# A DLRM tower on one core: ids spread by a matmul and copied to SBUF, one-hot blocks compared with a scalar per partition, and the tile loop in series

## The chip, the cores and the metric

The kernel runs on one core of a Trainium2 chip. The metric is device time in microseconds. TensorE multiplies into PSUM, ScalarE (ACT) and VectorE (DVE) move PSUM to SBUF and do elementwise work, GpSimd (POOL) issues the indirect gathers, SyncE (SP) the plain loads.

## What is computed

For 512 samples, 26 ids pick one row of 128 numbers from each of 26 tables. Together with the dense row that makes 27 fields; all their pairwise dot products, the dense row twice, and three layers give one number:

```
e = stack([tbl_f[ids[:, f]] for f in range(26)], axis=1)            # 512 x 26 x 128
combined = concatenate([dense[:, None, :], e], axis=1)              # 27 fields
inter = einsum('bfd,bgd->bfg', combined, combined)[:, iu, ju]       # 351 pairs
h = concatenate([dense, inter, dense], axis=1)
h = maximum(h @ W_top1 + b_top1, 0)                                 # 512
h = maximum(h @ W_top2 + b_top2, 0)                                 # 256
y = h @ W_top3
```

## The kernel before

**Two ways to fetch rows.** Seven tables of 1000 rows (`ONEHOT`) are looked up by products: row numbers are compared with the ids, and the one-hot blocks (8 of 125 x 512 per table) are multiplied with the table, split in `high` (rounded to fp32r, ScalarE) and `low` (the rest, VectorE), 16 matmuls per table (line 340). The other 19 fields are gathered by GpSimd, in six groups per tile (line 276), and transposed on TensorE (line 317). Row buffers exist twice, so the gathers of tile t wait for the transposes of tile t-2.

**First phase.** SyncE broadcasts the ids of each table over 128 partitions (`idw`, line 234) ahead of each table's load; ScalarE converts them to f16 (`idh`); VectorE compares them with `row_h` in two instructions (line 683), one into `staged` (bf16), which ScalarE widens to `onehot`, one into `onehot` directly; `low` is one instruction (line 701). The rows found go to `CT` for tile 0 and to `found` for the others, from which ScalarE copies eight fields per tile (`fixed_fields`). The six groups of tile 0 are transposed between the look-ups of tables 4 to 6. GpSimd fills `ident` (line 259), which TensorE's 11 warm-up products wait for, and clears `Z` before its first gather.

**Tiles.** Four tiles of 128 samples; `CT` holds 27 fields of a sample side by side (padded to 32), two buffers. A product set (line 363, 8 matmuls, each of 4 samples against themselves) leaves 32 samples' products in PSUM; a tile has four sets, in two PSUM buffers. ScalarE copies 14 columns per sample to `MG` (`base_columns`, four copies a set), VectorE merges 13 more over them under a mask (`merge`, line 656). Set r waits for the merge of set r-2. `move` then carries `MG` to `Z` in 16 copies per engine and tile (ScalarE L491, VectorE L644), in two parts. Layer 1 (lines 370, 377) multiplies `Z` and the dense rows, 40 records of 128 columns a tile (each fp32 matmul has two), layer 2 (line 403) 16, layer 3 (line 411) 4.

**Order.** The tile loop on each engine is written out by hand. In tile t TensorE does sets 0 and 1, layer 1 blocks 0 and 1 of tile t-1, set 2, layer 1 blocks 2 and 3 of tile t-1, set 3, layer 2 of tile t-1, with the transposes of tile t+1 between; tile 2's layer 1 comes before tile 3's products, its layer 2 among them. ScalarE and VectorE follow the same shift. ScalarE's order in a tile is base 0, base 1, move 0, base 2, ..., base 3, move 1.

## Time and profile before

| | us |
|---|---|
| median of 3 runs | 138.65 (138.22 to 139.34) |
| the profiled execution | 138.98 |
| its span, first to last instruction | 137.2 |
| busy: TensorE / VectorE / ScalarE / GpSimd | 107.4 / 82.2 / 89.7 / 88.4 |
| granted TensorE clock, mean | 0.925 |

The span is 1.8 us shorter than the execution's own time. A busy share is an average over parts of the kernel with different limits; where the time goes is read from the chain and from the timeline.

### The profile page before, as it was taken

How to read it: one execution, taken by the hardware profiler on the slowest of the kernel's cores; microseconds unless marked ns; L12 is line 12 of the kernel's file. 1: busy time of each engine (PE TensorE's matmuls, PEld its weight loads, DVE VectorE, ACT ScalarE, POOL GpSimd, SP SyncE). 2: the span in 40 equal slices, each digit the busy share in tenths (PEclk: the TensorE clock that was granted, in tenths of full speed). 3: DMA queues.
4: the chain of work that ended last, by engine and by line, in shares of the span. 5: the costliest groups of instructions: out<-in, count | busy, mean ns of one | idle time of the engine just before them, and what ended most of it. 6: DMA issues, size and time to landing. Idle time of an engine off the chain costs nothing.

```text
span 137.2 us, 2139 instructions
## 1 busy us (share of the span) xinstructions
PE 107.4 (78%) x710; PEld 95.2 (69%) x710; DVE 82.2 (60%) x183; ACT 89.7 (65%) x216; POOL 88.4 (64%) x90
## 2 busy tenths in 40 slices
PE   2937999892997926947559960978999789997694
PEld 2915788581785816946559960967999679996691
DVE  5097999996669520268238982075796733388411
ACT  7495999917988822245499992359598843498311
POOL 6888898988788878777777877787778760000000
PEclk9995599999599995599999999599999999999999
DMA  2899999999742462112212221222122210000000
GB/s 56 215 247 241 235 225 224 201 226 241 173 113 50 99 157 57 50 45 57 57 45 55 57 55 41 62 57 56 39 60 61 57 39 19 0 7 0 0 0 1
DMA packets 8114, 12.63 MB, mean 92 GB/s; under 512 B 3484, under 2 KB 4508, under 8 KB 8103
## 3 DMA queue, kind: packets, MB, share of 16 engines
q1 hardware_dynamic: 5671, 7.51, 23.9%
q0 software_dynamic: 2432, 4.99, 14.6%
q8 instruction: 5, 0.08, 0.3%
q14 instruction: 6, 0.05, 0.1%
HBM read 12.49 MB, written 0.00 MB: 91 GB/s over the span
## 4 chain that ended last, share of the span: by engine, by line
POOL 48%; PE 24%; issue 13%; ACT 9%; DVE 2%; DMA 2%; POOLq 0%
POOL rows L276 46%; PE pS L363 8%; PE pS L377 7%; ACT Z L491 6%; PE pS L403 3%; PE pT L317 2%; DVE MG L656 2%; DMA rows<-in_tbl_dram,ids_sb 2%; PE pS L370 1%; PE pT L377 1%; PE pS L411 1%; ACT MG L491 1%; ACT h L533 1%; POOL ident L259 1%; POOL Z L267 1%
## 5 line engine op out<-in xcount | busy, mean ns | idle before, releaser
L276 POOL DMA_INDIRECT rows<-in_tbl_dram,ids_sb x76 | 85.3, 1123 | 23.0 <-issue 22.4
L656 DVE COPY_PREDICATED MG<-mask,pS 32x104 f32<-32x104 int32 x64 | 17.9, 279 | 29.1 <-ACT MG L491 28.1
L363 PE MATMUL pS<-CT 128*123 128x108 f32 x256 | 33.1, 291 | 2.4 <-DVE MG L656 1.4
L363 PEld LDWEIGHTS pS<-CT 128*123 128x123 f32 x256 | 32.1, 208 | 3.2 <-DVE MG L656 1.8
L317 PE MATMUL pT<-ident,rows 128*128 128x128 f32 x76 | 13.3, 294 | 13.7 <-DMA rows<-in_tbl_dram,ids_sb 13.7
L491 ACT COPY MG<-pS 32x112 f32<-32x112 f32 x64 | 15.5, 243 | 12.0 <-PE pS L363 11.0
L491 ACT COPY CT<-pT 128x512 f32<-128x512 f32 (+1 forms) x12 | 11.0, 914 | 15.1 <-PE pT L317 14.7
L340 PE MATMUL pS<-onehot,high 125*128 125x512 f32 x56 | 17.4, 453 | 4.5 <-ACT onehot L491 3.1
L317 PEld LDWEIGHTS pT<-ident,rows 128*128 128x128 f32 x76 | 9.2, 150 | 15.9 <-DMA rows<-in_tbl_dram,ids_sb 15.5
L491 ACT COPY Z<-MG 32x64 f32<-32x64 f32 (+3 forms) x64 | 18.6, 291 | 1.4 <-DVE MG L656 0.3
L340 PEld LDWEIGHTS pS<-onehot,high 125*128 125x128 f32 x56 | 11.4, 214 | 7.9 <-ACT onehot L491 4.0
L377 PE MATMUL pS<-Z,w1z 128*128 128x128 f32 x112 | 15.0, 277 | 2.0 <-ACT Z L491 2.0
L340 PE MATMUL pS<-onehot,low 125*128 125x512 f32 x56 | 15.9, 433 | 0.0
L377 PEld LDWEIGHTS pS<-Z,w1z 128*128 128x128 f32 x112 | 13.6, 192 | 2.4 <-DVE Z L639 2.1
L491 ACT CAST onehot<-staged 125x2048 fp32r<-125x2048 bf16 (+1 forms) x7 | 14.6, 2085 | 0.0
L683 DVE TENSOR_TENSOR onehot<-row_h,idh 125x2048 fp32r<-125x2048 f16 (+1 forms) x7 | 14.4, 2056 | 0.2 <-PE pS L340 0.2
L340 PEld LDWEIGHTS pS<-onehot,low 125*128 125x128 f32 x56 | 12.3, 219 | 3.0
L639 DVE COPY CT<-pT 128x384 f32<-128x384 f32 (+2 forms) x12 | 10.0, 836 | 6.5 <-PE pT L317 4.9
L644 DVE TENSOR_TENSOR Z<-MG 32x64 f32<-32x64 f32 (+1 forms) x48 | 12.2, 255 | 0.7
L683 DVE TENSOR_TENSOR staged<-row_h,idh 125x2048 bf16<-125x2048 f16 (+1 forms) x7 | 9.3, 1336 | 4.8 <-ACT idh L491 4.8
L701 DVE TENSOR_TENSOR low<-tab,high 125x1024 fp32r<-125x1024 f32 x7 | 8.6, 1226 | 2.3 <-ACT high L491 2.3
L491 ACT CAST high<-tab 125x1024 fp32r<-125x1024 f32 x7 | 7.3, 1048 | 1.9 <-DMA tab<-in_tbl_dram 1.9
(47 smaller groups left out, 88.3 us busy)
## 6 DMA issues: line engine op xcount, KB each, us to landing
tab<-in_tbl_dram SPq DMA_DIRECT2D x7, 480.0 KB
idw<-in_ids_by_table_dram SPq DMA_DIRECT2D x7, 256.0 KB, 11.3
rows<-in_tbl_dram,ids_sb POOLq DMA_INDIRECT x76, 2.6
w1x<-in_W_top_dram SPq DMA_DIRECT2D x2, 256.0 KB
w_sb<-in_W_top_dram SPq DMA_DIRECT2D x1, 512.0 KB, 4.8
w1z<-in_W_top_dram SPq DMA_DIRECT2D x14, 26.0 KB
dense_sb<-in_r_dense_output_dram SPq DMA_DIRECT2D x1, 256.0 KB, 6.6
w1z<-in_W_top_dram SPq DMA_DIRECT2D x16, 4.0 KB
```

What stands on the lines that cost most here:

```text
L276: pool.indirect_dma_start(out=rows[t % 2][:, PLACE[f], :], out_offset=None, in_=tables[f - 1][:, :], in_offset=bass.IndirectOffsetOnAxis(a ...
L317: last = nc.tensor.transpose(pT[i % 2][:, n, :], rows[t % 2][:, PLACE[f], :], ident[:, :])
L340: last = nc.tensor.matmul(bank, part[:, odd, k * DIM:(k + 1) * DIM], onehot[:, odd, k, :], start=(part is high and k == STAGED[odd]), stop ...
L363: last = nc.tensor.matmul(pG[r % 2][0:GRAM_ROWS, q, 0:QUADS * FIELDS].rearrange("p (s f) -> p s f", s=QUADS), CT[t % 2][:, :, :].rearrange ...
L377: last = nc.tensor.matmul(layer1_block(t, m), w1z[:, k, m * P:(m + 1) * P], Z[t % 2][:, k, :], start=False, stop=(k == KZ - 1))
L403: last = nc.tensor.matmul(pH[m][:, 2, :], w2_sb[:, k, m * P:(m + 1) * P], h1[t % 2][:, k, :], start=(k == 0), stop=(k == M1 - 1))
L491: return nc.scalar.copy(dst, src)
L639: return nc.vector.tensor_copy(dst, src)
L644: return nc.vector.tensor_tensor(dst, src, src, ALU.max)
L656: last = nc.vector.copy_predicated(out_cols, keep, table_columns(r, s, 0, SHIFT))
L683: return nc.vector.tensor_tensor(out, row_h[:, ks, :], idh[:, i % IDW, None, :].to_broadcast([PT, ks.stop - ks.start, BATCH]), ALU.is_equal)
L701: nc.vector.tensor_tensor(low[:, i % 2, :], tab[:, i, :], high[:, i % 2, :].bitcast(fp32), ALU.subtract).then_inc(low_ready, 1)
```

## The change

- **Ids.** SyncE loads all ids once (`idt`, 26 x 512), ScalarE rounds them to fp32r (`idr`). Per table one matmul spreads one row of ids over 125 partitions (`spread_ids`), ScalarE copies it from PSUM to SBUF (`idb`). The `idw` broadcasts, `idh`, `row_h`, `staged` and the widening go. The seven tables are loaded without a wait between; the first-layer weight pieces follow.
- **One-hot.** VectorE makes each of the 8 blocks by one tensor_scalar (512 elements, fp32 in, fp32r out) with a scalar per partition; `low` is made in 4 parts.
- **Found rows.** One copy per table puts them into `CT` for all four tiles; `found` goes. `CT` holds all 512 samples, in an order in which sample s*32+q of a tile stands at q*4+s. Tile 0's six groups are copied by ScalarE, from table 2 on.
- **Layouts.** `MG` is [P, 14, 32] instead of [P, 32, 14]: the 14 columns of a sample are now 128 bytes apart, its samples side by side. `Z` is [P, 4, 4, 32]: runs of 16 samples side by side are read and written.
- **Order.** A tile runs in series: sets 0 to 3, two transpose groups of the next tile, layer 1, layer 2, layer 3 of the same tile, with the other transposes between. The loop over look-ups is unrolled, warm-up is 8 products instead of 11, `Z` is cleared by VectorE.

The core of the diff (of the new order only the new lines stand here; before.py's is told above):

```diff
-        MG = sb("MG", [P, P // QUADS, BLOCKS])
+        MG = sb("MG", [P, BLOCKS, PQ])
-        Z = [sb(f"Z{i}", [P, KZ, P]) for i in range(2)]
+        Z = [sb(f"Z{i}", [P, QUADS, KZ, PQ]) for i in range(2)]
...
+            sp.dma_start(idt[:, :], ids_by_table[:, :]).then_inc(idt_in, 16)
+            load_table(0)
+            sp.dma_start(dense_sb[:, :, :], dense.rearrange("(t p) d -> p t d", p=P)).then_inc(dense_in, 16)
+            for i in range(1, NOH):
+                load_table(i)
             sp.dma_start(w1x[:, 0, :], w1[0:DIM, :]).then_inc(wx_in, 16)
             sp.dma_start(w1x[:, 1, :], w1[DIM + PAIRS:2 * DIM + PAIRS, :]).then_inc(wx_in, 16)
-            load_w1z(pieces[EARLY:])
+            sp.wait_ge(w1z_zero, 1)
...
-            for i in range(2):
-                pool.memset(Z[i][:, :, :], 0.0).then_inc(z_zero, 1)
...
+            return MG[of_quadrant(s), 0:n, r * PER_SET:(r + 1) * PER_SET].rearrange("p b q -> p q b")
         def move_merged(copy, samples, t, part, done):
+            q0 = part * PER_MOVE
             for s in samples:
                 for j in range(QUADS):
-                    n = (BLOCKS - j + QUADS - 1) // QUADS
-                    q0 = part * PER_MOVE
-                    b = q0 * QUADS + s
-                    src = MG[used_rows(s), q0:q0 + PER_MOVE, j:j + QUADS * (n - 1) + 1:QUADS]
-                    dst = Z[t % 2][PAD * j:PAD * j + src.shape[0], 0:n, b:b + QUADS * (PER_MOVE - 1) + 1:QUADS]
-                    last = copy(dst.rearrange("p k q -> p q k"), src)
+                    n = min(KZ, BLOCKS - KZ * j)
+                    dst = Z[t % 2][PAD * j:PAD * j + FIELDS, s, 0:n, q0:q0 + PER_MOVE]
+                    last = copy(dst, MG[of_quadrant(s), KZ * j:KZ * j + n, q0:q0 + PER_MOVE])
...
+            def spread_ids(i):
+                if i >= 2:
+                    pe.wait_ge(idb_ready, i - 1)
+                f = ONEHOT[i]
+                nc.tensor.matmul(pI[i % 2][0:PT, :], pick[:, f - 1:f].to_broadcast([TABLES, PT]), idr[:, :],
+                                 start=True, stop=True).then_inc(spread, 1)
+            def look_up(i):
+                if i >= 2:
+                    pe.wait_ge(found_ready, i - 1)
+                pe.wait_ge(high_ready, i + 1)
+                for half in range(2):
+                    pe.wait_ge(onehot_ready, 2 * i + half + 1)
+                    for k in range(half * KT // 2, (half + 1) * KT // 2):
+                        nc.tensor.matmul(pF[i % 2], high[:, i % 2, k * DIM:(k + 1) * DIM], onehot[:, i % 2, k, :],
+                                         start=(k == 0), stop=False)
+                pe.wait_ge(low_ready, i + 1)
+                for k in range(KT):
+                    last = nc.tensor.matmul(pF[i % 2], low[:, i % 2, k * DIM:(k + 1) * DIM], onehot[:, i % 2, k, :],
+                                            start=False, stop=(k == KT - 1))
                 last.then_inc(found_ps, 1)
...
+            pe.wait_ge(found_ready, NOH)
+            pe.wait_ge(x_field, 1)
+            for t in range(TILES):
+                pe.wait_ge(ct_pad, t + 1)
+                wait_evacuated(t, NG - 2)
+                wait_evacuated(t, NG - 1)
+                for r in range(SETS):
+                    product_set(t, r)
+                transposes(t + 1, 0)
+                transposes(t + 1, 1)
+                if t == 0:
+                    pe.wait_ge(wz_in, 16 * len(pieces))
+                    pe.wait_ge(w1s_ready, 1)
+                if t:
+                    pe.wait_ge(y_ready, t)
+                for m in range(M1):
+                    layer1_dense(t, m)
+                    layer1_pairs(t, m)
+                transposes(t + 1, 2)
+                if t == 0:
+                    pe.wait_ge(w2_in, 16)
+                    pe.wait_ge(small_in, 16 * SMALL)
+                layer2(t)
+                transposes(t + 1, 3)
+                layer3(t)
+                transposes(t + 1, 4)
+                transposes(t + 1, 5)
+            t = TILES - 1
             pe.wait_ge(merged, 2 * (SETS * TILES - 1))
             for m in range(M1):
+                layer1_dense(t, m)
+            for m in range(M1):
+                layer1_pairs(t, m)
+            pe.wait_ge(y_ready, t)
+            layer2(t)
+            layer3(t)
...
+            def rows_found(i):
+                act.wait_ge(found_ps, i + 1)
+                f = ONEHOT[i]
+                copy(all_columns(f), by_quadrant(pF[i % 2])).then_inc(found_ready, 1)
+            def ids_spread(i):
+                act.wait_ge(spread, i + 1)
+                if i >= 2:
+                    act.wait_ge(onehot_ready, 2 * (i - 1))
+                copy(idb[:, i % 2, :], pI[i % 2][0:PT, :]).then_inc(idb_ready, 1)
...
+            act.wait_ge(ident_ready, 1)
+            copy(pick[:, :], ident[0:TABLES, 0:TABLES]).then_inc(pick_ready, 1)
+            act.wait_ge(idt_in, 16)
+            copy(idr[:, :], idt[:, :]).then_inc(idr_ready, 1)
+            ids_spread(0)
+            act.wait_ge(zero_ready, 1)
+            copy(w1z[:, :, :], zero[:, None, :].to_broadcast([P, KZ, HID1])).then_inc(w1z_zero, 1)
+            for i in range(NOH):
...
                 base_columns(t, 0)
                 base_columns(t, 1)
+                base_columns(t, 2)
                 move(t, 0)
+                base_columns(t, 3)
                 if t == TILES - 1:
                     break
+                move(t, 1)
                 group(t + 1, 1)
+                hidden1(t)
+                hidden2(t)
+                group(t + 1, 3)
+                group(t + 1, 5)
+            t = TILES - 1
+            move(t, 1)
+            hidden1(t)
+            hidden2(t)
...
+            copy(row_f[:, :], row_i[:, :]).then_inc(row_f_ready, 1)
+            for i in range(2):
+                nc.vector.memset(Z[i][:, :, :, :], 0.0).then_inc(z_zero, 1)
+            pad(0)
+            dve.wait_ge(row_f_ready, 1)
             for i in range(NOH):
+                dve.wait_ge(idb_ready, i + 1)
                 if i >= 2:
                     dve.wait_ge(found_ps, i - 1)
+                for half in range(2):
+                    for k in range(half * KT // 2, (half + 1) * KT // 2):
+                        last = nc.vector.tensor_scalar(onehot[:, i % 2, k, :], idb[:, i % 2, :], row_f[:, k:k + 1], None,
+                                                       ALU.is_equal)
+                    last.then_inc(onehot_ready, 1)
                 dve.wait_ge(tab_in[i], 32)
                 dve.wait_ge(high_ready, i + 1)
+                n = KT * DIM // LOW_PARTS
+                for part in range(LOW_PARTS):
+                    cols = slice(part * n, (part + 1) * n)
+                    last = nc.vector.tensor_tensor(low[:, i % 2, cols], tab[:, i, cols], high[:, i % 2, cols].bitcast(fp32),
+                                                   ALU.subtract)
+                last.then_inc(low_ready, 1)
...
                 merge(t, 0)
                 merge(t, 1)
+                merge(t, 2)
                 move(t, 0)
                 merge(t, 3)
+                move(t, 1)
                 if t == TILES - 1:
                     break
+                group(t + 1, 0)
+                if t + 2 < TILES:
+                    pad(t + 2)
+                hidden1(t)
+                group(t + 1, 2)
+                hidden2(t)
+                result(t)
+                group(t + 1, 4)
+            t = TILES - 1
+            hidden1(t)
+            hidden2(t)
+            result(t)
```

## Rows read from the trace of the kernel before

**Rows 1.** The page, part 4: the chain that ended last, share of the span by line.

```profile
POOL rows L276 46%; PE pS L363 8%; PE pS L377 7%; ACT Z L491 6%; PE pS L403 3%; PE pT L317 2%; DVE MG L656 2%; DMA rows<-in_tbl_dram,ids_sb 2%; PE pS L370 1%; PE pT L377 1%; PE pS L411 1%; ACT MG L491 1%; ACT h L533 1%; POOL ident L259 1%; POOL Z L267 1%
```

**Rows 2.** The view of line 276, the gathers: durations, and issue to landing.

```profile
L276 POOL DMA_INDIRECT rows<-in_tbl_dram,ids_sb x76: 940/944/2234, 4.3 to 111.6; - x76
...
DMA to landing us min/median/max: 2.4/2.6/9.3
```

**Rows 3.** Timeline (start, duration, instruction, idle before): first products of tiles 0 and 3.

```profile
53.45 5.84 PE L363 MATMUL pS<-CT 128*123 128x108 f32 x32
...
115.91 7.37 PE L363 MATMUL pS<-CT 128*123 128x108 f32 x64
```

**Rows 4.** Timeline, TensorE: look-ups at low and full clock, and one layer 1 block.

```profile
14.83 3.09 PE L340 MATMUL pS<-onehot,low 125*128 125x512 f32 x8
...
27.90 2.00 PE L340 MATMUL pS<-onehot,low 125*128 125x512 f32 x8
...
128.99 1.06 PE L377 MATMUL pT<-Z,w1z 128*128 128x128 f32 x8
```

**Rows 5.** Groups by line and shape: busy us, mean ns, idle before.

```profile
L656 DVE COPY_PREDICATED MG<-mask,pS 32x104 f32<-32x104 int32 x48 | 13.2, 276 | 28.8 <-ACT MG L491 28.1
L491 ACT COPY MG<-pS 32x112 f32<-32x112 f32 x48 | 11.6, 242 | 11.8 <-PE pS L363 11.0
...
L701 DVE TENSOR_TENSOR low<-tab,high 125x1024 fp32r<-125x1024 f32 x7 | 8.6, 1226 | 2.3 <-ACT high L491 2.3
L491 ACT COPY CT<-pT 128x512 f32<-128x512 f32 x8 | 8.5, 1062 | 10.0 <-PE pT L317 9.6 <-issue 0.3
...
L491 ACT CAST high<-tab 125x1024 fp32r<-125x1024 f32 x7 | 7.3, 1048 | 1.9 <-DMA tab<-in_tbl_dram 1.9
L644 DVE TENSOR_TENSOR Z<-MG 32x64 f32<-32x64 f32 x24 | 6.4, 267 | 0.4
...
L683 DVE TENSOR_TENSOR staged<-row_h,idh 125x2048 bf16<-125x2048 f16 x4 | 4.9, 1222 | 3.7 <-ACT idh L491 3.7
L491 ACT COPY Z<-MG 32x64 f32<-32x64 f32 x16 | 4.9, 305 | 0.9 <-DVE MG L656 0.3
...
L669 DVE TENSOR_SCALAR h<-pS,b_sb 128x128 f32<-128x128 f32 x7 | 2.2, 347 | 3.8 <-PE pT L377 1.9 <-PE pS L377 1.8
...
L491 ACT COPY xT<-pT 128x512 f32<-128x512 f32 x1 | 0.6, 577 | 0.0
```

**Rows 6.** Timeline of the first phase: GpSimd, VectorE, ScalarE.

```profile
1.31 1.07 POOL L259 TENSOR_SCALAR_AFFINE_SELECT ident<-ident 128x128 f32<-128x128 f32 x1 [0.16 <-POOL ident L257]
...
6.37 1.89 ACT L491 COPY w1z<-zero 128x2048 f32<-128x2048 f32 x1
...
12.30 1.48 DVE L683 TENSOR_TENSOR staged<-row_h,idh 125x2560 bf16<-125x2560 f16 x1
12.37 2.23 POOL L276 DMA_INDIRECT rows<-in_tbl_dram,ids_sb  x1 [0.30 <-issue]
...
44.62 0.94 POOL L276 DMA_INDIRECT rows<-in_tbl_dram,ids_sb  x1 [0.30 <-issue]
...
45.01 0.19 DVE L707 TENSOR_SCALAR after<-behind 128x13 int32<-128x13 int32 x1
```

**Rows 7.** The page, part 2: granted clock and DMA rate in 40 slices of 3.43 us.

```profile
PEclk9995599999599995599999999599999999999999
...
GB/s 56 215 247 241 235 225 224 201 226 241 173 113 50 99 157 57 50 45 57 57 45 55 57 55 41 62 57 56 39 60 61 57 39 19 0 7 0 0 0 1
```

**Rows 8.** Timeline, TensorE: two transposes after an idle stretch.

```profile
66.62 0.44 PE L317 MATMUL pT<-ident,rows 128*128 128x128 f32 x2 [2.12 <-DMA rows<-in_tbl_dram,ids_sb]
...
85.50 1.11 PE L317 MATMUL pT<-ident,rows 128*128 128x128 f32 x4 [4.25 <-DMA rows<-in_tbl_dram,ids_sb]
```

**Rows 9.** Windows: from:to, length, TensorE busy (records), granted clock, DMA share, GB/s.

```profile
85.00:86.00 1.00, 0.50 (x3) 0.72 0.21 53
...
88.00:89.00 1.00, 1.00 (x8) 0.57 0.33 82
```

More of the change, by code:

```diff
@@ L135, in dlrm_tower @@
         pY = pH[0][0:1, 3, :]
+        pI = [pS[:, 4 + i, :] for i in range(2)]
+        pF = [pS[:, i, :] for i in range(2)]
         last_blocks = [pS[:, 0, 0:P], pT[0][:, 0, :], pS[:, 1, 0:P], pT[1][:, 0, :]]
@@ L198, in dlrm_tower @@
         out_done = sem("out_done")
-        SMALL = 3
-        WZ = 2 * SHIFT + sum(KZ - (g + 1) // QUADS for g in range(SHIFT))
+        pieces = weight_pieces()
         block = ctx.enter_context(nc.Block())
@@ L241, in _ @@
+            for i in range(1, NOH):
+                load_table(i)
             sp.dma_start(w1x[:, 0, :], w1[0:DIM, :]).then_inc(wx_in, 16)
             sp.dma_start(w1x[:, 1, :], w1[DIM + PAIRS:2 * DIM + PAIRS, :]).then_inc(wx_in, 16)
-            load_w1z(pieces[EARLY:])
+            sp.wait_ge(w1z_zero, 1)
+            for b, f, parts, n, row in pieces:
+                p0, k = PAD * (b // KZ) + f, b % KZ
+                src = w1[row:row + parts * n, :]
+                if n == 1:
+                    sp.dma_start(w1z[p0:p0 + parts, k, :], src).then_inc(wz_in, 16)
+                else:
+                    sp.dma_start(w1z[p0:p0 + 1, k:k + n, :], src.rearrange("(o n) h -> o n h", o=1)).then_inc(wz_in, 16)
@@ L345, in _ @@
-            with pe.Fori(0, LOOPED // 2) as pair:
-                for odd in range(2):
-                    look_up(2 * pair + odd, odd, pS[:, odd::2, :][:, bass.ds(pair, 1), :].rearrange("p i b -> p (i b)"))
-            pe.wait_ge(xT_ready, 1)
-            for i in range(LOOPED, NOH):
-                for g in FIRST_GROUPS.get(i, ()):
-                    transposes(0, g)
-                if i >= BANKS:
-                    pe.wait_ge(found_ready, i - 1)
-                look_up(i, i % 2, found_bank(i))
+            def spread_ids(i):
[4 more added lines that the diff above has]
+                                 start=True, stop=True).then_inc(spread, 1)
@@ new lines, in _ @@
+            for _ in range(WARM_UP):
+                nc.tensor.matmul(pT[0][:, 0, :], ident[:, :], ident[:, :], start=True, stop=True)
+            pe.wait_ge(pick_ready, 1)
+            pe.wait_ge(idr_ready, 1)
+            spread_ids(0)
+            spread_ids(1)
+            pe.wait_ge(dense_in, 16)
+            for t in range(TILES):
+                last = nc.tensor.transpose(pT[1][:, t, :], dense_sb[:, t, :], ident[:, :])
+            last.then_inc(xT_ps, 1)
+            for i in range(NOH):
+                if i in FIRST_GROUPS:
+                    pe.wait_ge(xT_ready, 1)
+                for g in FIRST_GROUPS.get(i, ()):
+                    transposes(0, g)
+                look_up(i)
+                if i + 2 < NOH:
+                    spread_ids(i + 2)
@@ L579, in _ @@
                     act.wait_ge(xT_ready, 1)
-                    fixed_field(0, 0, xT)
+                    copy(all_columns(0), by_quadrant(xT[:, :])).then_inc(x_field, 1)
+                if i >= 1:
+                    rows_found(i - 1)
                 for g in FIRST_GROUPS.get(i, ()):
-                    if g % 2:
-                        group(0, g)
-            rows_found(NOH - 2)
-            fixed_field(1, 0, xT)
-            act.wait_ge(found_ready, NOH - 1)
-            for i, f in enumerate(ONEHOT[:-1]):
-                fixed_field(1, f, found[:, i, :])
+                    group(0, g)
@@ L699, in _ @@
                 dve.wait_ge(tab_in[i], 32)
                 dve.wait_ge(high_ready, i + 1)
-                nc.vector.tensor_tensor(low[:, i % 2, :], tab[:, i, :], high[:, i % 2, :].bitcast(fp32),
-                                        ALU.subtract).then_inc(low_ready, 1)
-                for g in FIRST_GROUPS.get(i, ()):
-                    if g % 2 == 0:
-                        group(0, g)
+                n = KT * DIM // LOW_PARTS
[3 more added lines that the diff above has]
+                                                   ALU.subtract)
```

396 lines of the change are left out of this document (95 added, 301 removed).

## The prediction

> **What bounds the kernel now.** I read the page's chain first: the gathers issued by GpSimd (L276) are 46% of it, TensorE 24% [rows 1]. One gather takes 0.94 us, 0.3 us lies before the next, and its rows land 2.6 us after its start [rows 2]; so 19 gathers, one tile's worth, take about 23.7 us. Then I cut the span with the timeline: the products of tile 0 start at 53.45 us, those of tile 3 at 115.91 [rows 3], the span ends at 137.2. So there are three parts: a first phase (look-ups) of 53.5 us, three tiles in 62.5 us (20.8 each; the last gather, started at 111.6 [rows 2], lands at 114.2, just ahead of tile 3's products), and a tail of 21.3 us for the last tile. The gathers set the middle part because the order of work lays layer 1 of tile t-1 under the products of tile t. The change removes this overlap, and shortens the first phase. The question is which is larger.
>
> **First phase.** Removed: the seven broadcasts of ids (1.8 MB), the f16 comparisons, the widening on ScalarE and the copies to `found`. Added per table, at full clock:
> - TensorE: 16 look-up matmuls in two groups of 8, each 2.00 us as now [rows 4], one more for the spread (0.25) and the transposes of one group (0.45): 4.7 us.
> - ScalarE: `high` 1.05, `idb` as the copy to `xT` 0.58, `rows_found` and one group of tile 0, each as CT<-pT 1.06 [rows 5]: 3.8 us.
> - VectorE: no row shows such a comparison. Between 128 elements in 347 ns (a tensor_scalar with a scalar per partition, [rows 5]) and 2048 in 1222 ns (`staged`, two elements a cycle, [rows 5]) I bound it: 512 elements at two a cycle are 0.27 us plus about 0.13 of start, 0.40; at one a cycle 0.53+0.13 = 0.67. Eight take 3.3 or 5.4 us. `low` in four parts of 256 is 4 x 0.35 = 1.45 (1226 ns in one piece now). Per table 4.7 or 6.8 us. I take the first.
>
> By the Trainium skill ("VectorE: DVE Perf Modes", The perf-mode tier table) an fp32 tensor_scalar from SBUF to SBUF runs at 2x: 512/2 cycles against 512, which gives the 4.7 and not the 6.8. No row here has the fp32 form.
>
> The chain: the affine_select, now held until 2.38 us by a copy on VectorE [rows 6], ends near 1.6; 8 warm-up products (a quarter fewer) end near 5.2; two spreads, then `idb` 0 at 6.3; the w1z copy (1.89 us, [rows 6]) delays `high` 0 to 9.3. Look-up 0 runs at the low clock as now (8 matmuls in 3.09 us, [rows 4]) and ends at 15.4. Six more at 4.7 to 4.9 us (TensorE and VectorE are both full, ScalarE is not), the last transposes and `rows_found` put tile 0's products at 44; I take 45, since VectorE has under 1 us of room. The tables no longer queue behind ids: 0.5 MB at the 230 GB/s of that stretch [rows 7] is 2.2 us per table, less than 4.7, so the loads are covered. Price: 45 - 53.5 = -8.5 us.
>
> The new Z memsets on VectorE (2 x 0.6) lie ahead of `idb` 0, in its wait; GpSimd loses them (1.0 us) and starts its gathers about 1.4 us earlier. The 60 w1z loads wait for w1z_zero, near 9 us, and layer 1 asks for them near 58: there are 0.8 us for each, so I take them as hidden. A gather that meets VectorE waits for the end of what runs there; with instructions of 0.4 us that adds about as much to its 1.24 us: 1.65 to 1.7 each in this phase. Nineteen gathers must land before look-up 6 at 38.4, and so they do, at 36.
>
> **Tiles.** All of a tile now runs in series: four product sets, layer 1, layer 2, layer 3, with the next tile's transposes between. MG and Z have changed their layouts. ScalarE copies 512 elements to `xT` in 577 ns and the same number to CT, at a step of 128 bytes, in 1062 [rows 5]: 0.95 ns per element for the step. MG is now written at a step of 128 bytes: a copy of 112 elements goes from 242 ns to about 350, four from 1.02 to 1.42 us; a merge (276 ns) to about 360, four 1.5 us. Z is written in runs of 16: a move of 64 elements from 305 ns to 250 on ScalarE, 8 moves 2.0 us, and 1.9 on VectorE (267 ns each now). Lower bound for the MG writes: no step cost at all, 1.02.
>
> From the start of the sets (0): sets 0 and 1 end at 1.9 and 3.6. ScalarE copies set 0 until 3.35, VectorE's merge ends at 4.2 and lets set 2 go (to 6.0), set 3 follows to 7.75. ScalarE: set 1 to 5.1, set 2 from 6.05 to 7.5, moves to 9.5, set 3 to 10.9; VectorE's merge to 11.7, its moves to 13.6. Layer 1 starts there. It is 38 records at 0.11 us (8 in 1.06 with its fill, [rows 4]): 4.3 us. Relu of ScalarE 0.7, layer 2 1.8 (16 records at 0.11), its relu 0.4, transposes and copy of group 3 1.1, transposes and copy of group 5 0.95: 22.9 us in all.
>
> To this comes the clock. TensorE has nothing from 8.6 (two groups of transposes after set 3) to 13.6, 5 us. In the row of the granted clock there are four falls to half after idle stretches [rows 7]; in one of them TensorE had idled for 4.25 us when work came at 85.5 [rows 8]; the clock was already falling, and was back after 88.6, 3 us into the work [rows 9]. The longest of the half-clock stretches, two slices of 3.43 us near 55 us, held some 5.8 us of work. Of layer 1's 4.3 us the first 3 to 5.8 us go at 1.2 GHz instead of 2.4, which costs 1.4 to 2.6 us. I take 2.1, so a tile is 25.0 us. Price: 75 - 62.5 = +12.5 us.
>
> The Trainium skill ("SBUF — State Buffer", The SBUF "cachelines" note under The DMA port swizzle) says that accesses which cross to a new 16-byte line pay a penalty; the pair 577 and 1062 ns agrees. By the rule alone the old Z copies also paid it, and what MG loses is in part what Z gains back, as in the sum.
>
> The gathers are then no longer last: with 25 done by 44 us (1.7 us each) the remaining 51 end near 108 and land at 110, and the tile loop asks for the last at 118, so they hide. The 0.6 us pads on VectorE lie in its wait for layer 1.
>
> **Tail.** The same chain with ScalarE's slower MG copies: moves end at 13.35, 32 records of layer 1 take 3.65, relu 0.7, half of layer 2 1.05; its relu, layer 3, the copy of y and the output take 2.9 as now: 21.65. TensorE is idle from 7.75 to 10.95 and again to 13.35, where now it has layer 2 of tile 2; at half clock layer 1 loses another 1.4 us: 23.0. Price +1.7.
>
> **The sum.** -8.5 + 12.5 + 1.7 = +5.7 on the profiled execution's own 138.98 us (span 137.2): 144.7. That execution is 0.3 above the median of 138.65, so 144.5 is the forecast, 4.2% slower.
>
> **Rivals.**
> (a) Faster: the clock stays up and the MG step costs nothing. For it: an idle stretch of 2.1 us at 64.5 [rows 8] brought no fall [rows 7]. Against it: 5 us is longer than the 4.25 that did, and the CT copies show the step's cost. A tile is then 21.5 us, the gathers bound the loop (tile 3 starts at 111), the tail is 20.1: span 131, time 133. The point from which this decides is a tile of 24.0 us: 45 + 3 x 24.0 + 21 is about today's span, so 1 us per tile flips the sign.
> (b) About equal: only one of the two holds (MG at its old price, clock falls). A tile is 23.6, the tail 21.3: 45 + 70.8 + 21.3 = 137.1, time 138.7.
> (c) VectorE and GpSimd hold each other up in the first phase. The gather of 12.37 us, started during `staged`, took 2.23 us and ended 0.82 after `staged` did, and the affine_select waited for a copy [rows 6]. If a gather can't get in between the comparisons, only about 1.5 are done per table, look-ups 3 to 6 wait for their rows, and tile 0 starts some 7 us later, near 52: time 151.5. If the comparisons wait for gathers (0.94 us for one gap of 0.3 us), a table takes 12 us and the time passes 180. Against this: `after`, a tensor_scalar, ran in 0.19 us inside a gather of 0.94 us, and neither grew [rows 6].
> By the Trainium skill ("SBUF — State Buffer", Who interferes with whom) a two-port VectorE instruction and GpSimd exclude each other for a whole instruction, and the first to start wins; that is this rival. The affine_select agrees; `after` inside a gather does not, if it ran on two ports.
> (d) The comparisons run at one element a cycle: VectorE needs 6.8 us per table, tile 0 starts at 57: span 155, time 157.
>
> **Chances.** Forecast 0.50 (own range 141 to 148), (a) 0.12, (b) 0.14, (c) 0.15, (d) 0.09. From low to high: 133, 138.7, 144.5, 151.5, 157 and beyond. Leaving out most of (a), all of (d) and the worst of (c) gives 137.5 to 152. A measurement of this kernel can tell about 1% from no change: faster by over 1% 0.14, within 1% 0.13 (most of (b)), slower 0.73.
>
> **What would show it.** In the profile after: tile 0's products start at 45 us (52 or 57: (c), (d)); a comparison at about 0.4 us start to start; gathers of 0.94 to 1.5 us while the comparisons run; MG copies of 0.35 us and ScalarE Z moves of 0.25; granted clock at half at each tile's layer 1; tile starts 25 us apart; TensorE no longer waiting for `rows` ahead of tile 3. The prediction is wrong if the tile starts are 24 us or less apart, or tile 0 starts later than 50.

## The result and the profile after

The changed kernel takes 165.38 us (median of 4 runs, 164.59 to 169.96), the one before 139.0 (4 runs, 138.22 to 139.6): a ratio of 1.188 (95% interval 1.179 to 1.198), so 19% slower. The forecast was 144.5 us, range 137.5 to 152. The direction was right; the size was wrong by 21 us, outside the range. The profiled execution took 165.26 us, span 163.5. Some executions of a kernel run over 1.5% longer than its shortest (here the one of 169.96 us): the ratios leave them out, and of the profiled executions further down those of e1, e2 and e6 are such.

The page of the kernel after, parts 1, 2, 4 and 5:

```profile
span 163.5 us, 2154 instructions
...
PE 118.4 (72%) x711; PEld 102.2 (63%) x711; DVE 101.0 (62%) x247; ACT 76.1 (47%) x182; POOL 84.6 (52%) x88
...
PEclk9956999869999996599999957999975999999569
...
PE 58%; DVE 23%; ACT 12%; issue 5%; POOL 0%; POOLq 0%; DVEq 0%; ACTq 0%
DVE MG L546 16%; PE pS L347 13%; PE pS L319 10%; PE pS L334 10%; PE pS L323 9%; DVE Z L534 6%; PE pS L360 5%; ACT MG L435 4%; ACT CT L435 4%; PE pT L301 3%; PE pT L373 2%; PE pS L340 2%; PE pT L347 2%; PE pS L309 2%; ACT h L474 1%
...
L546 DVE COPY_PREDICATED MG<-mask,pS 27x104 f32<-27x104 int32 x64 | 39.4, 616 | 19.4 <-ACT MG L435 18.2
...
L435 ACT COPY MG<-pS 27x112 f32<-27x112 f32 x64 | 21.8, 340 | 20.3 <-PE pS L334 19.4
L588 DVE TENSOR_SCALAR onehot<-idb,row_f 125x512 fp32r<-125x512 f32 x56 | 23.0, 480 | 7.4 <-ACT idb L435 7.4
```

In the chain the gathers have gone from 46% [rows 1] to nothing, as foreseen. Its largest line is now one that had 2%: the merge into `MG` (L546, before L656). Part 5 says why: one merge takes 616 ns, where it took 276 [rows 5] and I had put it at about 360. The other prices held: ScalarE's `MG` copy 340 ns (I said 350), a comparison 480 ns by itself, and eight in 3.26 us in the timeline, so (3.26 - 0.48) / 7 = 0.40 from start to start (I said 0.40).

The timeline of the kernel after, first phase, tile 0, and the starts of the product sets of the other tiles:

```profile
6.21 3.26 DVE L588 TENSOR_SCALAR onehot<-idb,row_f 125x512 fp32r<-125x512 f32 x8 [3.29 <-ACT idb L435]
...
9.50 2.23 POOL L246 DMA_INDIRECT rows<-in_tbl_dram,ids_sb  x1 [0.30 <-issue]
...
31.10 0.63 PE L301 MATMUL pT<-ident,rows 128*128 128x128 f32 x4 [1.52 <-issue]
31.48 3.47 PE L319 MATMUL pS<-onehot,high 125*128 125x512 f32 x8
...
47.00 3.82 PE L334 MATMUL pS<-CT 128*128 128x108 f32 x32 [1.10 <-ACT CT L435]
...
52.52 2.04 PE L334 MATMUL pS<-CT 128*128 128x108 f32 x16 [1.70 <-DVE MG L546]
...
59.71 2.51 DVE L546 COPY_PREDICATED MG<-mask,pS 27x104 f32<-27x104 int32 x4
62.25 1.82 DVE L534 TENSOR_TENSOR Z<-MG 27x64 f32<-27x64 f32 x8
64.13 2.07 PE L347 MATMUL pS<-Z,w1z 128*128 128x128 f32 x8 [6.02 <-DVE Z L534]
66.42 1.91 PE L347 MATMUL pS<-Z,w1z 128*128 128x128 f32 x8
68.55 1.45 PE L347 MATMUL pS<-Z,w1z 128*128 128x128 f32 x8
70.07 1.06 PE L347 MATMUL pS<-Z,w1z 128*128 128x128 f32 x8
...
77.05 3.79 PE L334 MATMUL pS<-CT 128*128 128x108 f32 x32 [0.88 <-ACT CT L435]
...
107.04 3.79 PE L334 MATMUL pS<-CT 128*128 128x108 f32 x32 [0.87 <-ACT CT L435]
...
135.75 3.79 PE L334 MATMUL pS<-CT 128*128 128x108 f32 x32 [0.87 <-ACT CT L435]
```

These starts answer to [rows 3]. They cut the span as the forecast did:

| part (us) | before | predicted | after |
|---|---|---|---|
| first phase | 53.5 | 45 | 47.0 |
| tiles 0 to 2 | 62.5 | 75 | 88.75 (30.05, 29.99, 28.71) |
| tail | 21.3 | 23 | 27.75 |
| span | 137.2 | 143 | 163.5 |

So of the miss of 20.5 us, 2 are in the first phase and 18.5 between tile 0's first product and the end. In tile 0 four merges take 2.51 us (1.5 predicted), set 2 waits 1.70 us for them, and layer 1 starts 17.1 us after the sets instead of 13.6. TensorE has then waited 6.02 us, and the windows (from:to, length, busy share with records of PE, PEld, DVE, ACT, POOL, granted clock, DMA share, GB/s) show what that does to its clock:

```profile
61.00:62.00 1.00, 0.00 (x0) 0.00 (x0) 0.99 (x2) 0.95 (x5) 0.69 (x2) 1.00 0.13 33
62.00:63.00 1.00, 0.00 (x0) 0.00 (x0) 0.93 (x4) 0.94 (x5) 0.70 (x2) 0.77 0.12 33
...
68.00:69.00 1.00, 1.00 (x7) 1.00 (x7) 0.56 (x2) 0.00 (x0) 0.69 (x2) 0.50 0.23 66
69.00:70.00 1.00, 1.00 (x9) 1.00 (x9) 0.06 (x1) 0.00 (x0) 0.93 (x1) 0.81 0.23 66
```

The clock is falling from 2.4 GHz in 62:63, while TensorE has nothing, stands at 1.2 GHz in 68:69, and begins to come back only in 69:70, 5 us into layer 1: the first 8 matmuls take 2.07 us instead of 1.06.

### The profile page after: what moved, and what is told of

Same layout as the page of the kernel before. It is cut to its first block, busy times and chain, and to the rows that moved or that the text cites. A ratio compares the mean times of both kernels' runs of the same rounds, so it can differ in the third digit from the quotient of the medians.

```text
span 163.5 us, 2154 instructions
## 1 busy us (share of the span) xinstructions
PE 118.4 (72%) x711; PEld 102.2 (63%) x711; DVE 101.0 (62%) x247; ACT 76.1 (47%) x182; POOL 84.6 (52%) x88
## 4 chain that ended last, share of the span: by engine, by line
PE 58%; DVE 23%; ACT 12%; issue 5%; POOL 0%; POOLq 0%; DVEq 0%; ACTq 0%
DVE MG L546 16%; PE pS L347 13%; PE pS L319 10%; PE pS L334 10%; PE pS L323 9%; DVE Z L534 6%; PE pS L360 5%; ACT MG L435 4%; ACT CT L435 4%; PE pT L301 3%; PE pT L373 2%; PE pS L340 2%; PE pT L347 2%; PE pS L309 2%; ACT h L474 1%
## 5 line engine op out<-in xcount | busy, mean ns | idle before, releaser
L246 POOL DMA_INDIRECT rows<-in_tbl_dram,ids_sb x76 | 83.3, 1096 | 24.3 <-issue 22.6
L546 DVE COPY_PREDICATED MG<-mask,pS 27x104 f32<-27x104 int32 x64 | 39.4, 616 | 19.4 <-ACT MG L435 18.2
L334 PE MATMUL pS<-CT 128*128 128x108 f32 x256 | 31.5, 279 | 12.2 <-DVE MG L546 8.5
L347 PE MATMUL pS<-Z,w1z 128*128 128x128 f32 x112 | 23.3, 376 | 22.4 <-DVE Z L534 17.8
L334 PEld LDWEIGHTS pS<-CT 128*128 128x128 f32 x256 | 29.5, 192 | 14.6 <-DVE MG L546 9.8
L347 PEld LDWEIGHTS pS<-Z,w1z 128*128 128x128 f32 x112 | 21.5, 285 | 23.2 <-DVE Z L534 18.4
L435 ACT COPY MG<-pS 27x112 f32<-27x112 f32 x64 | 21.8, 340 | 20.3 <-PE pS L334 19.4
L588 DVE TENSOR_SCALAR onehot<-idb,row_f 125x512 fp32r<-125x512 f32 x56 | 23.0, 480 | 7.4 <-ACT idb L435 7.4
L435 ACT COPY Z<-MG 27x64 f32<-27x64 f32 x64 | 15.0, 234 | 6.7 <-DVE MG L546 6.0
L435 ACT COPY CT<-pT 128x512 f32<-128x512 f32 (+2 forms) x15 | 13.4, 908 | 2.7 <-PE pT L301 2.4
L534 DVE TENSOR_TENSOR Z<-MG 27x64 f32<-27x64 f32 (+1 forms) x48 | 10.0, 209 | 0.8
L596 DVE TENSOR_TENSOR low<-tab,high 125x256 fp32r<-125x256 f32 x28 | 10.0, 416 | 0.3 <-ACT high L435 0.3
```

The costliest lines, as they stand in the source:

```text
L246: pool.indirect_dma_start(out=rows[t % 2][:, PLACE[f], :], out_offset=None, in_=tables[f - 1][:, :], in_offset=bass.IndirectOffsetOnAxis(a ...
L334: last = nc.tensor.matmul(pG[r % 2][:, q, 0:QUADS * FIELDS].rearrange("p (s f) -> p s f", s=QUADS), four.rearrange("p s f -> p (s f)"), fo ...
L347: last = nc.tensor.matmul(layer1_block(t, m), w1z[:, k, m * P:(m + 1) * P], Z[t % 2][:, :, k, :], start=False, stop=(k == KZ - 1))
L435: return nc.scalar.copy(dst, src)
L534: return nc.vector.tensor_tensor(dst, src, src, ALU.max)
L546: last = nc.vector.copy_predicated(out_cols, keep, table_columns(r, s, 0, SHIFT))
```

## The experiments

The theory after the result: (T) the write of `MG` at a step of 128 bytes makes each merge dear, and this, in a chain without overlap, is most of the miss; the clock takes a further part. Against it stood: (R1) it is the serial order and its clock alone; (R2) the new ids path, with VectorE and GpSimd in each other's way. "Body" below is my cut for all of them: from tile 0's first product to the end of the span. It leaves out the first phase, which differs from execution to execution. Start and body are each of one profiled execution; the last column has the times of all runs, or their median:

| kernel | tile 0 starts | body | time, us |
|---|---|---|---|
| before | 53.45 | 83.8 | 139.0 |
| after | 47.00 | 116.5 | 165.38 |
| e1 old `MG` layout | 49.76 | 100.4 | 148.76, 151.99 |
| e2 merge walks by rows | 52.92 | 101.0 | 149.7, 155.7 |
| e3 pitch of 33 | 46.15 | 116.3 | 164.2 |
| e4 before + step in `MG` | 52.87 | 92.7 | 147.4, 150.6 |
| e5 all `MG` writes by rows | 50.29 | 94.4 | 146.52, 148.96 |
| e6 e1 + TensorE kept busy | 49.16 | 91.7 | 140.37, 142.74 |
| e7 e1 + compare from PSUM | 55.88 | 100.0 | 157.38, 157.77 |
| e8 e1 + before's order | 47.31 | 88.0 | 138.52 (10 runs) |
| e9 e5 + kept busy | 45.91 | 88.8 | 136.52, 138.68 |
| e10 plain copy as merge | 48.89 | 102.0 | 152.82 |
| e11 e5 + before's order | 48.75 | 86.4 | 137.33 (4 runs) |
| e12 e11 + kept busy | 47.40 | 86.6 | 135.81 (4 runs) |

The kernel before took 138.81 us beside e1 to e4, 139.2 beside e5 to e8, 139.72 beside e9 to e12.

**e1: only the old layout of `MG` back.**

```diff
-        MG = sb("MG", [P, BLOCKS, PQ])
+        MG = sb("MG", [P, PQ, BLOCKS])
...
-                    last = copy(dst, MG[of_quadrant(s), KZ * j:KZ * j + n, q0:q0 + PER_MOVE])
+                    last = copy(dst, MG[of_quadrant(s), q0:q0 + PER_MOVE, KZ * j:KZ * j + n].rearrange("p q b -> p b q"))
```

> The changed kernel with MG in its old layout (14 columns of a sample side by side); Z, its order of samples and everything else stay. Theory 1 (the step of 128 bytes on MG's writes is what the tile loop pays, above all in the merge): a merge falls from 615 to about 288 ns, a copy to MG from 340 to about 242, ScalarE's moves to Z rise from 241 to about 300 because they now read at a step; layer 1 of a tile starts 12.5 us after its products instead of 17.1; four tiles save 4.5 us each, the time falls from 165.4 to about 147. Rival (the merge is slow for another reason: 27 partitions instead of 32, or VectorE held up by the gathers): merges stay above 500 ns, and the time stays above 160.

The view of the tile `MG` in e1 (count, then ns min/median/max, first and last start, form):

```profile
L435 ACT COPY MG<-pS x64: 242/243/246, 51.9 to 137.3; 27x112 f32<-27x112 f32 x64
L546 DVE COPY_PREDICATED MG<-mask,pS x64: 269/279/293, 52.5 to 137.9; 27x104 f32<-27x104 int32 x64
```

The body gets 16.1 us shorter, and by the shorter of its two runs the time falls by 16.6 us (165.38 to 148.76). The merge is back at 279 ns; partitions, elements and order are those of the kernel after. So T holds: the layout of `MG` costs 16 us of body. That is not yet the miss of 18.5 us, since the forecast had already counted a part of the step's cost (merges at 360 ns, copies at 350); e10 below separates the two. And at 100.4 e1 is still 16.6 above before, so the serial order costs as much again beside it.

**e2: the merge alone writes in runs of 8, and takes the step on the PSUM side.** The layout stays.

```diff
-                        out_cols = merged_columns(r, s, SHIFT)
-                        keep = mask[of_quadrant(s), None, :].to_broadcast([FIELDS, PER_SET, SHIFT])
-                        last = nc.vector.copy_predicated(out_cols, keep, table_columns(r, s, 0, SHIFT))
+                        out_cols = merged_columns(r, s, SHIFT).rearrange("p q b -> p b q")
+                        keep = mask[of_quadrant(s), :, None].to_broadcast([FIELDS, SHIFT, PER_SET])
+                        last = nc.vector.copy_predicated(out_cols, keep, table_columns(r, s, 0, SHIFT).rearrange("p q b -> p b q"))
```

> The changed kernel, only the merge walks its elements the other way: for each of the 13 columns the 8 samples side by side in MG (runs of 32 bytes), while it reads PSUM at a step of 512 bytes. Theory 1 (the write's step is dear): a merge falls from 615 to 290 to 360 ns, 3 us per tile, time about 153. Rival (what is dear is any access of a predicated copy that is not contiguous, reads included): the merge stays near 615 ns or grows, time 165.

Tile `MG` in e2:

```profile
L546 DVE COPY_PREDICATED MG<-mask,pS x64: 257/268/280, 55.9 to 140.9; 27x104 f32<-27x104 int32 x64
```

The same elements cost 268 ns instead of 615 by the order of the walk alone: it is the stepped write, not the layout as such. (The mask is walked the other way too, but in e1 it is walked as in the kernel after, and the merge takes 279 ns.) The step in PSUM costs nothing here. The tiles are 25.6, 26.1 and 25.0 us, about 4 us shorter each where I expected 3. But this execution started tile 0 at 52.92, 6 us later than the kernel after, with an identical first phase. Its timeline there:

```profile
21.51 4.21 POOL L246 DMA_INDIRECT rows<-in_tbl_dram,ids_sb  x1 [0.30 <-issue]
...
26.86 3.24 DVE L588 TENSOR_SCALAR onehot<-idb,row_f 125x512 fp32r<-125x512 f32 x8
...
30.03 1.42 DVE L596 TENSOR_TENSOR low<-tab,high 125x256 fp32r<-125x256 f32 x4
30.54 4.21 POOL L246 DMA_INDIRECT rows<-in_tbl_dram,ids_sb  x1 [0.30 <-issue]
...
41.17 1.09 PE L301 MATMUL pT<-ident,rows 128*128 128x128 f32 x4 [5.42 <-issue]
41.91 3.76 PE L319 MATMUL pS<-onehot,high 125*128 125x512 f32 x8
```

Three gathers in a row (one more started at 26.02) took 4.21 us each, one per table: the one of 21.51 started ahead of the comparisons of 22.35 and ended 0.12 us after them. TensorE then stood 5.42 us for rows, whose last gather started only at 35.05 and landed 6.0 us later, and the eight matmuls behind worked at the low clock. The eight comparisons took 3.24 us all the same. That is rival (c) of the prediction, in an execution of a kernel whose first phase is that of the kernel after.

**e3: a pitch of 33 instead of 32 elements**, so a step of 132 bytes.

```diff
-        MG = sb("MG", [P, BLOCKS, PQ])
+        MG_wide = sb("MG", [P, BLOCKS, PQ + 1])
+        MG = MG_wide[:, :, 0:PQ]
```

> The changed kernel, MG with a pitch of 33 samples per column: the step is 132 bytes instead of 128, nothing else. Rival to theory 1 (a power of two as a step hits the same bank again and again): merge near 290 ns, MG copy near 242, time about 148. Theory 1 (any step beyond the neighbouring word costs this): merge 615, MG copy 340, time 165.

The merge took 600/611/628 ns, the `MG` copy 350 ns, the body 116.3: no change. It is not a matter of a power of two.

**e4: the step alone, in the kernel before.**

```diff
-        MG = sb("MG", [P, P // QUADS, BLOCKS])
+        MG = sb("MG", [P, BLOCKS, P // QUADS])
...
-            return MG[used_rows(s), r * PER_SET:(r + 1) * PER_SET, 0:n]
+            return MG[used_rows(s), 0:n, r * PER_SET:(r + 1) * PER_SET].rearrange("p b q -> p q b")
...
-                    src = MG[used_rows(s), q0:q0 + PER_MOVE, j:j + QUADS * (n - 1) + 1:QUADS]
+                    src = MG[used_rows(s), j:j + QUADS * (n - 1) + 1:QUADS, q0:q0 + PER_MOVE].rearrange("p b q -> p q b")
```

> The kernel before, with MG alone laid out as in the change (columns 128 bytes apart); Z, first phase and the overlapped order stay. Theory 1: merges go to about 615 ns and MG copies to 340, 1.3 us more per merge of a set, four sets per tile. In the overlapped order a part hides behind layer 1 of the tile before: I expect 8 to 12 us in all, 148 to 151 us. Rival (the change's 26 us come from the serial order alone): within 2 us of 139.

Tile `MG` in e4:

```profile
L656 DVE COPY_PREDICATED MG<-mask,pS x64: 603/618/643, 56.8 to 132.4; 32x104 f32<-32x104 int32 x48, 27x104 f32<-27x104 int32 x16
```

The step has the same price under the other kernel. The body grows by 9.0 us there against 16.1 in the serial order: with overlap a part of the merges is hidden, but far from all.

**e5: ScalarE's base copies by rows too** (e2 plus the same rearrangement of `copy(merged_columns(r, s, BLOCKS), ...)`).

> The kernel of the run with the merge by rows, now with ScalarE's copies to MG by rows too (runs of 8 samples, PSUM read at a step): all else as in the changed kernel, serial order included. If only the write's step costs, the MG copy falls from 342 to about 240 ns and a tile is 1.2 us shorter than with the merge alone by rows: 24.5 instead of 25.7 us. If ScalarE pays the same for a stepped read, 342 ns stay and nothing moves.

The `MG` copy takes 243 ns, the merge 268, the Z moves of ScalarE 241. The new layout now costs nothing at its writes and keeps its gain at the moves: tiles of 24.6, 23.9 and 23.9 us, 6 us less in the body than e1. The change's layout was good; its walk was not.

**e6: TensorE kept busy in its wait for layer 1** (on e1): 14 products of `ident` with itself per tile, results unused.

```diff
+                    if m == 0:
+                        for _ in range(KEEP):
+                            nc.tensor.matmul(pH[1][:, 3, :], ident[:, :], ident[:, :], start=True, stop=True)
...
+            for _ in range(KEEP):
+                nc.tensor.matmul(pH[1][:, 3, :], ident[:, :], ident[:, :], start=True, stop=True)
```

> The run with MG's old layout, and 14 products of `ident` with itself per tile (0.22 us each, into an unused part of PSUM) between the first dense product of layer 1 and its wait for Z. They compute nothing. Theory 2 (the serial order idles TensorE for 4 to 6 us ahead of layer 1, and its clock falls): with the work in the gap the granted clock stays full, layer 1 takes 4.4 us instead of 6.8, the tile starts are 23 us apart instead of 25 to 26.5, the tail 1.5 us shorter; 8 us less in all. Rival (the clock has nothing to do with it): unchanged, 148.8, or slower by the added work.

The page and the timeline of e6:

```profile
PEclk9986999997799999999999999999999999999999
...
62.49 1.16 PE L348 MATMUL pS<-Z,w1z 128*128 128x128 f32 x8 [1.41 <-DVE Z L540]
63.71 1.06 PE L348 MATMUL pS<-Z,w1z 128*128 128x128 f32 x8
```

No fall after the first phase; layer 1 of tile 0 takes 4.5 us, where it took 7.25 in e1 and 6.8 in the kernel after. The body is 8.7 us shorter, by adding 56 products (112 records of TensorE); the shorter runs of the two kernels differ by 8.4. This is the clock's part in the loss, with the waits of e1.

**e7: compare straight from PSUM, no `idb`** (on e1; the waits, which follow, are left out).

```diff
-                        last = nc.vector.tensor_scalar(onehot[:, i % 2, k, :], idb[:, i % 2, :], row_f[:, k:k + 1], None,
+                        last = nc.vector.tensor_scalar(onehot[:, i % 2, k, :], pI[i % 2][0:PT, :], row_f[:, k:k + 1], None,
```

> The run with MG's old layout, but the comparisons read the spread ids in PSUM (ScalarE's copy to SBUF goes), so VectorE has no SBUF tensor input and works one element a cycle. Theory 3 (the comparisons in SBUF shut the gathers out: one took 2.2 us in the changed kernel's trace, three took 4.2 in the run with the merge by rows, and a look-up waited 5 us for the rows): gathers during the comparisons go back to 0.94 us, no wait of TensorE for rows in the first phase. The comparison goes from 0.40 to about 0.67 to 0.75 us start to start, a table to 7 us, so tile 0 starts at 55 to 58 instead of 47 to 53 and the time grows by 5 to 8 us over the run with MG's old layout. If the gathers stay above 2 us, theory 3 falls.

Ratio 1.130 (1.122 to 1.138). The timeline, the page's group and the view of line 246 in e7:

```profile
19.49 5.35 DVE L585 TENSOR_SCALAR onehot<-pS,row_f 125x512 fp32r<-125x512 f32 x8
...
L585 DVE TENSOR_SCALAR onehot<-pS,row_f 125x512 fp32r<-125x512 f32 x56 | 37.4, 737 | 3.3 <-PE pS L309 3.3
...
L246 POOL DMA_INDIRECT rows<-in_tbl_dram,ids_sb x76: 940/944/1316, 3.7 to 100.2; - x76
```

Comparisons cost 0.66 us from start to start, near the upper bound of the prediction, and tile 0 starts at 55.88, where rival (d) had 57. No gather took over 1.32 us, so it is the comparisons from SBUF that lock the gathers out. Both sides of R2 in one run: the copy to SBUF lets tile 0 start 3 to 10 us earlier than here (at 45.9 to 52.9 in the table), and gathers that are held up, as in e2, are its price.

By the Trainium skill ("VectorE: DVE Perf Modes", Why PSUM operands drop a tier) an fp32 instruction with an operand in PSUM runs at 1x. The pair 0.40 us from SBUF and 0.66 from PSUM agrees.

**e8: before's overlapped order with the new ids path and old `MG`** (e1 plus the order of work of the kernel before; TensorE's part, shortened, the other engines' queues follow it).

```diff
-                for r in range(SETS):
-                    product_set(t, r)
+                product_set(t, 0)
...
+                product_set(t, 1)
...
+                next_tile(0)
+                if t < TILES - 1:
+                    layer1(t - 1, 0, 1)
+                product_set(t, 2)
...
```

> The changed kernel's first phase (ids spread by a matmul, comparisons, one CT for all samples) and its Z, with MG's old layout and the overlapped order of the kernel before (layer 1 of tile t-1 under the products of tile t); tile 1's first transposes come after set 1 of tile 0. It tells what the first phase is worth by itself. The gathers end at 109 to 112 us instead of 111.6, so tile 3 starts at 112 to 114 and the tail is 21.3: span 134 to 136, time 135 to 138, 1 to 3% faster than before. If the serial order was not what cost the time, it stays near the 148.8 of the run with MG's old layout.

Ratio 0.990 (0.984 to 0.995). The order alone is worth 12.4 us of body against e1, or some 10 us by the shorter run of e1 and the median of e8. The first phase is 6.1 us shorter than before's, but only 1%, some 1.5 us, arrives at the end. The timeline of e8 shows where it goes:

```profile
83.25 1.09 PE L301 MATMUL pT<-ident,rows 128*128 128x128 f32 x4 [4.29 <-DMA rows<-in_tbl_dram,ids_sb]
```

TensorE waits for rows again: the last gather starts at 109.5 (111.6 before, [rows 2]), and they bound the tiles as they did.

**e9: e5 with TensorE kept busy**, the serial order with both causes out.

> The changed kernel in its serial order, with both causes taken out together: MG written by rows (merge 268 ns, copy 243 ns) and 14 products of `ident` with itself in each gap ahead of layer 1, which compute nothing. If the step and the clock are what cost the time, and add up: 147 (by rows alone) less 7.5 (the clock) gives 139 to 140, of the 165.4 of the changed kernel; tile starts 22 us apart. If they overlap, it stays above 142.

136.52 and 138.68 us beside 139.72 before; tiles of 23.0, 22.6 and 22.6, where I expected a time of 139 to 140 and tiles of 22. Two executions are too few to prove a gain, but the 26 us of loss are gone without touching the order. Against e5 the products in the gap are worth 5.6 us of body, less than in e6 against e1: the waits ahead of layer 1 are shorter in e5 (3.4 to 3.9 us) than in e1 (4.1 to 4.5).

**e10: the merge as a plain copy with the same step.**

```diff
-                        keep = mask[of_quadrant(s), None, :].to_broadcast([FIELDS, PER_SET, SHIFT])
-                        last = nc.vector.copy_predicated(out_cols, keep, table_columns(r, s, 0, SHIFT))
+                        last = nc.vector.tensor_copy(out_cols, table_columns(r, s, 0, SHIFT))
```

> The changed kernel with its MG and its step of 128 bytes, but the merge is a plain copy of the 104 elements: it leaves the mask out, so the upper columns are overwritten everywhere. It prices what I assumed, that a merge pays for the step what a copy pays. If the step alone is dear for VectorE at this shape, it takes 615 ns as the masked copy does; if the masked copy is what makes the step dear, it takes 300 to 370 ns and the time is near 152.

Tile `MG` in e10:

```profile
L545 DVE COPY MG<-pS x64: 319/332/349, 51.9 to 138.0; 27x104 f32<-27x104 f32 x64
```

This kernel leaves the mask out, so its output is not the model's; it is there for its time. With the same elements and the same step a plain copy takes 332 ns, 28 below my price for the merge. The predicated one takes 279 or 268 ns without the step (e1, e2) and 615 with it, so it is step and predicate together that are dear. Why, no run shows. e10 is also the kernel that my prediction priced: body 102.0 where the sum said 98.

**e11 and e12: the best version.** e11 is e5 in before's order; e12 adds 28 `ident` products where TensorE waits for rows in tiles 0 and 1.

```diff
+                def keep_busy(i, n):
+                    wait_evacuated(t + 1, i - 2)
+                    for _ in range(n):
+                        nc.tensor.matmul(pT[i % 2][:, 0, :], ident[:, :], ident[:, :], start=True, stop=True)
...
+                    for i, n in ((3, 8), (4, 4), (5, 4)):
+                        keep_busy(i, n)
+                        next_tile(i)
```

> The run with the new first phase and the overlapped order, now with MG written by rows. The gathers still set when tile 3 starts (near 114), so the gain is in the tail: merges 10 ns shorter, moves to Z 241 instead of 294 ns on ScalarE and 182 instead of 203 on VectorE, 16 of them in a row: 0.8 us or more less, 136 to 138 us, 1 to 2% faster than before.

> The same, and TensorE kept at work where it waits for gathered rows in tiles 0 and 1 (28 products of `ident`, which compute nothing). The clock no longer falls there, but what follows waits for gathers anyway: the start of tile 3 stays with the last gather, and the time within 1 us of the run without it. If the clock fell on the path, it is 2 to 3 us faster.

e11 took 137.33 us (135.02 to 138.53), e12 135.81 (134.57 to 137.69), ratio 0.970 (0.961 to 0.979) to before: 3% faster than before, and so the best version of this case. The page of e12:

```profile
PEclk9999999997799999999869999999999999999999
```

The body is the same as in e11 (86.6 and 86.4): the clock no longer falls after the first phase, except for one slice in part, but the products in between cost what that saves. The profiled executions of the two differ by 1.35 us in the first phase, which neither changes. So the gain of e12 over before is shown, and whether the filler products have a part in it stays open.

## Why the prediction was wrong

**The step that failed is "a merge (276 ns) to about 360, four 1.5 us".** I took the cost of a step in SBUF from plain copies of ScalarE (577 and 1062 ns, [rows 5]) and gave it to VectorE's `copy_predicated`. It measured 616, four in 2.51 us. The wait and the path were as foreseen, the size of this term was not. Against e10, which has the step but no predicate, the three tiles are 4.1, 3.5 and 3.5 us shorter and the tail 3.4: 14.5 of the 18.5 us. No row of the trace of before had a predicated write at a step, so this was an unknown cost with a bound only from below; I gave it the value of a different operation on a different engine and no upper end, and the range had nowhere to hold it.

**The other 4 us of the body** are small terms, read off e10. Its tiles are 25.9, 26.5 and 25.3 us where I had 25.0, its tail 24.35 where I had 23.0. Layer 1 starts 13.7 us after the sets on the mean (13.6 foreseen) and takes 6.4 (6.4 foreseen, with the clock); relus, layer 2 and the last transposes take 5.8 and not 5.0, which is 2.5 us over three tiles. In the tail layer 1's products with `Z` take 6.3 us and not 5.05, mostly by the low clock: I priced it at 1.4 us there, and e9, where it stays up, takes 2.5 us less for them.

**The clock: right in mechanism, near in size.** It fell in the wait before each layer 1. I priced it at 2.1 us per tile and 1.4 in the tail, 7.7 in all; e6 against e1 measures 8.7 of body and 8.4 by the shorter runs.

**The first phase: 47.0 instead of 45, in part rival (c).** The comparison's price, `affine_select` (0.29 us, no longer held), the copies and the tables' loads were right. I let a gather among comparisons take 1.65 to 1.7 us. In the kernel after they took 0.94 to 2.23; four transposes at 31.10 waited 1.52 us, and the next eight matmuls took 3.47 us instead of 2.00. The profile has only "issue" for this wait, but the last of the four gathers that these transposes need, the one that started at 20.74, can be followed to its landing (the view of `rows` in 21:22 and two windows of the kernel after, busy times in us):

```profile
L246 POOL DMA_INDIRECT rows<-in_tbl_dram,ids_sb x1: 1524/1524/1524, 20.7 to 20.7; - x1
DMA to landing us min/median/max: 10.3/10.3/10.3
...
20.00:22.00 2.00, 2.00 (x11) 1.54 (x11) 2.00 (x7) 1.70 (x3) 1.69 (x2) 1.00 0.97 227
22.00:26.00 4.00, 4.00 (x19) 2.93 (x18) 4.00 (x12) 2.56 (x4) 3.39 (x3) 1.00 0.98 190
```

Its rows were in 10.3 us after its start, at 31.0, just as the transposes began; the gather itself took 1.52 us of that. The prediction gave every gather 2.6 us from start to landing, the median of [rows 2], whose maximum is 9.3; but while the tables and weights load, the DMA engines are 97 and 98% busy, and the gathers that started before 21 us took 7.4 to 10.3, where the trace has their landing. It also asked only whether the nineteenth gather lands in time, and the one that came late was the eleventh. So this wait is one for a late landing. The gather had also started late, at 20.74, where ten gathers of 0.94 us with 0.3 us between would have put it near 16.2; how the 1.52 us divide between the two is open. In e2 the gathers that were held up had the larger part, three of them by 3.3 us each. I had given (c) the place of a rival of its own; it is a spread on every outcome: tile 0 starts anywhere from 45.9 to 52.9 us in the eleven kernels with this ids path and a comparison from SBUF. That gathers and comparisons meet differently in each is shown for e2 and the kernel after, and likely for the others. The second half of (c), comparisons that wait for gathers, appeared nowhere.

By the Trainium skill ("SBUF — State Buffer", Who interferes with whom) a VectorE instruction in a two-port mode and GpSimd shut each other out for a whole instruction. The gathers of 4.21 us in e2 agree as to GpSimd. There they stayed out over all eight instructions of a row, not over one, and VectorE's own 3.24 us did not grow.

**Rivals (a) and (b) failed** with their conditions: the clock fell and the step was not free. Kernels that meet the conditions show that the prices were near: e5 is (b), no cost of the step and a falling clock, with tiles of 24.1 us on the mean and a tail of 22.0 (23.6 and 21.3 foreseen); e9 is (a), with tiles of 22.7 and a tail of 20.6 (21.5 and 20.1). (d) did not happen here, but e7 shows that its price for the first phase was near, 55.88 for 57.

**What held:** the gathers stopped binding (tile 3 starts at 135.75, over 20 us after the last landed); ScalarE's `MG` copy 340 (350), its `Z` move 241 (250). The deciding point of the prediction, "a tile of 24.0 us", was not tested by itself, as it assumes tile 0 at 45: e5, with tiles of 24.1, has a span 7.5 above today's, but 5.3 of that are tile 0's start at 50.3. e9, with 22.7 and tile 0 at 45.9, is 2.5 below today's.

## What to carry to other kernels

Price a changed access pattern for each operation that writes through it: here the same 128-byte step cost ScalarE's copy some 100 ns (243 to 340) and VectorE's predicated copy some 340 (279 to 615), and turning the walk around, so that the step falls on the PSUM side, made both free. When a change takes an overlap away, count the idle time it gives TensorE twice, once as waiting and once as the low clock of the work behind it; fourteen unused products in each gap bought the second part back. Read how long a transfer takes in the stretch where it is needed, not over the whole kernel: the median from start to landing was 2.6 us, and 7.4 to 10.3 while the tables loaded. Where gathers meet rows of comparisons from SBUF the time varies from execution to execution, so compare such kernels by a cut that leaves that stretch out.

## What the runs showed of the hardware

- `copy_predicated` of 27x104 fp32 from PSUM to SBUF: 268 ns in runs of 8 elements (e2), 279 in runs of 13 (e1), 615 at a step of 128 bytes (kernel after), 611 at 132 (e3). A plain copy at the step of 128 bytes: 332 (e10).
- Reading PSUM at a step of 512 bytes cost VectorE's merge (268 ns in e2, 279 in e1) and ScalarE's copy (243 in e5 and in e1) nothing.
- A comparison of 125x512 fp32 with a scalar per partition: 0.40 us start to start from SBUF (kernel after), 0.66 from PSUM (e7).
- A gather that starts ahead of a row of eight such comparisons from SBUF can be held until the row ends: three of 4.21 us in e2, one of 5.00 in e5, instead of 0.94. With comparisons from PSUM the longest was 1.32 (e7).
- From a gather's start to the landing of its rows: 2.6 us at the median, 7.4 to 10.3 for those that started before 21 us (kernel after), with the DMA engines 97% busy in 20:22.
- TensorE's clock fell in every wait of 3.4 to 6.0 us ahead of layer 1's products with `Z` (e5 and the kernel after: the first eight took 2.07 or 2.08 us), and in none of those of 0.5 to 1.4 us that were left behind the added products (e6, e9: 1.13 to 1.16 us).
